# Running a second attention and a second expert layer as one interleaved program

### What does this kernel compute?

```python
xn = _layernorm(x)                                   # b, s = 4, 1024; d = 128
# attention: one projection serves as q, k and v; 16 heads of 8
p = (einsum('bsd,ed->bse', xn, Wv) + bv).reshape(b, s, 16, 8).transpose(0, 2, 1, 3)
scores = einsum('bhqd,bhkd->bhqk', p, p) / sqrt(8)
out = einsum('bhqk,bhkd->bhqd', softmax(scores), p)
attn = einsum('bsd,ed->bse', out.reshape(b, s, 128), Wo) + bo
# experts: 8, of width 256, the best 2 of each token are used
logits = xt @ gate_w.T + gate_b
top_v, top_i = top_k(logits, 2)
h0 = einsum('td,ehd->eth', xt, w0) + b0[:, None, :]
h1 = einsum('td,ehd->eth', xt, w1) + b1[:, None, :]
out_all = einsum('eth,edh->etd', h0 * silu(h1), w2) + b2[:, None, :]
ffn = sum of softmax(top_v) * out_all at top_i       # computed densely, with gates of zero
x = x + attn + ffn
```

### What was edited?

Block 1's attention and experts become one program: in each pair of head groups one expert tile is computed, a hidden half every two steps. Heads lie on row tiles of 32 partitions (24 rows of halves, 2 of maxima), so that the products of two heads use different rows of TensorE; the row layout is built through new tensors in DRAM. Maxima are reduced two banks at a time in every second slot. The scores of both pairs share one pair of banks, and the gate half, the value half, the head projection and the transposes share one bank. The down projection is one f32 product in place of three; the gates come by DMA as broadcasts (issued by ScalarE) and are multiplied on GpSimd. GpSimd splits the up weights before the attention starts; the splits of the down weights and the gates go.

```diff
--- before.py
+++ after.py
...
-    LAG, LAG1 = 3, 4
-    TURN, TURN1 = LAG + 2, LAG1 + 2
-    PROJECT_AT = 11
+    LAG, LAG1 = 3, 2
+    TURN = LAG + 2
+    SUMS_AT, REC_AT, ON_AT, PROJECT_AT, TURN_OUT_AT = 3, 5, 9, 7, 11
     assert 2 * E1 % 4 == 0
     WCH = 4
     GBS = 8
-    MAXIMA = 2 * 4 * HG * (N // TB)
-    CARRY = 16
-    SLOTS, T1, T0 = MAXIMA + 2, CARRY + 3, CARRY + 36
-    PRO, PRO_T0 = MAXIMA - CARRY + 1, 38
+    GBS1 = 4
+    UNITS = 4 * HG * (N // TB)
+    CYCLE = 22
+    TURN_AT = 1
+    CARRY = 8
+    SLOTS = 2 * CYCLE
+    PRO = 2 * CYCLE - CARRY - 1
     SLOTS_END = CARRY + 1
+    T1, T0, PRO_T0 = CARRY + TURN_AT, CARRY + CYCLE + TURN_AT, CYCLE - 1 + TURN_AT
     OD_W = ("od_half0", "od_half1")
-    MR = 3 * HG * DK
+    MR = 3 * DK
...
+        L = [sb("attn1", f"L{i}", [P, N], R32) for i in range(2)]
+        R = [sb("attn1", f"R{i}", [P, N], R32) for i in range(2)]
...
+        def first_unit(pos):
+            return 0 if pos == 0 else 3 * (pos // 2) + (-1 if pos % 2 == 0 else 1)
+        def unit_of(u):
+            return u // (HG * (N // TB)), u // HG % (N // TB), u % HG
         def seq_of(at):
             idx, kind = at
             if kind == "pro":
-                return ("turn", 0, 0) if idx == PRO_T0 else ("max", idx - (idx > PRO_T0), 0)
-            if idx < CARRY:
-                return "max", MAXIMA - CARRY + idx, 0
-            if kind == "end" or idx == T1:
-                return "turn", 1, 0
-            if idx == T0:
-                return "turn", 0, 1
-            return "max", idx - CARRY - (idx > T1) - (idx > T0), 1
-        def slot_bank(at):
-            return bank(4 + (at[0] + (0 if at[1] == "pro" else PRO)) % 3)
+                cycle = idx + (idx >= TURN_AT)
+                half, pos, ahead = cycle // CYCLE, cycle % CYCLE, 0
+            elif idx < CARRY:
+                half, pos, ahead = 1, CYCLE - CARRY + idx, 0
+            elif kind == "end":
+                return "turn", 1, 0, 0
+            else:
+                half, pos, ahead = (idx - CARRY) // CYCLE, (idx - CARRY) % CYCLE, 1
+            if pos == TURN_AT:
+                return ("turn", 1, 0, ahead - 1) if half == 0 else ("turn", 0, 0, ahead)
+            return ("two" if pos % 2 == 0 else "one"), half, first_unit(pos), ahead
...
             def load_lr(g, par):
-                for r, (l, q) in enumerate(((phd, phd), (phd, pld), (pld, phd))):
-                    sp.dma_start(R[par][HG * DK * r:HG * DK * (r + 1), :].bitcast(F32),
-                                 q[bass.ds(g * 32, 32), :]).then_inc(sem["lr"], 16)
-                    for j in range(HG):
-                        rows = slice(HG * DK * r + DK * j, HG * DK * r + DK * j + DK)
-                        sp.dma_start(L[par][rows, j, :].bitcast(F32), l[bass.ds(g * 32 + j * DK, DK), :]).then_inc(sem["lr"], 16)
+                for dst, scratch in ((L, lsc), (R, rsc)):
+                    sp.dma_start(dst[par][:].bitcast(F32), scratch[bass.ds(g * HG, HG), :, :].rearrange("h r n -> (h r) n")
+                                 ).then_inc(sem["lr"], 16)
             def store_halves(b):
                 sp.wait_ge(sem["pl"], nth(b))
                 sp.dma_start(phd[bass.ds(b * P, P), :], PH[:].bitcast(F32)).then_inc(sem["ph_w"], 16)
                 sp.dma_start(pld[bass.ds(b * P, P), :], PL[:].bitcast(F32)).then_inc(sem["ph_w"], 16)
+                sp.wait_ge(sem["ph_w"], b * 32 + 48)
+                for scratch, thirds in ((lsc, (phd, phd, pld)), (rsc, (phd, pld, phd))):
+                    for r, third in enumerate(thirds):
+                        sp.dma_start(scratch[bass.ds(b * (P // DK), P // DK), DK * r:DK * r + DK, :],
+                                     third[bass.ds(b * P, P), :].rearrange("(h d) n -> h d n", d=DK)).then_inc(sem["lr_w"], 16)
...
+                    if body:
+                        sp.wait_ge(sem["av"], g * 16 + AV0)
+                        load_lr(i * 2 + (par + 1), 1 - par)
+                    if par == 0 and not first:
+                        load_heads(i - 1)
+                    maxima(g, 1, par, g * SLOTS + (PRO + (T1 if body else CARRY)))
+                    store_out(g, 0)
+                    if par == 0 and not first:
+                        load_reciprocals(i - 1)
+                    if body:
+                        maxima(i * 2 + (par + 1), 0, 1 - par, g * SLOTS + (PRO + T0))
+                    if par == 1 and not first:
+                        store_tile(i - 1)
+                    store_out(g, 1)
...
+            pool.wait_ge(sem["w2_in"], 16 * 5)
+            pool.tensor_copy(W1H[:], W1R[:]).then_inc(sem["w1_h"], 1)
+            pool.wait_ge(sem["w1_h"], nth())
+            pool.tensor_tensor(W1L[:], W1R[:], W1H[:], ALU.subtract).then_inc(sem["w1_l"], 1)
...
+            def gated(n, p):
+                e = p // 2
+                pool.wait_ge(sem["ah"], nth_free(n * U1, p))
+                if p % 2 == 0:
+                    pool.wait_ge(sem[f"gh{e % GBS1}"], n * (E1 // GBS1 * 16) + 16 * (e // GBS1 + 1))
+                pool.wait_ge(sem["dn1"], nth_free(n * U1, p - 2))
+                pool.tensor_tensor(HF1[p % 2][:], AH[p % 2][:], GB1[e % GBS1][:], ALU.mult).then_inc(sem["hf1"], 1)
...
+                if kind == "two":
+                    nc.vector.tensor_reduce(MX[gp][:, half, u:u + 2], PB[:].rearrange("p (b k) -> p b k", k=TB),
+                                            AX.X, ALU.max).then_inc(sem["red"], 1)
                 else:
-                    e = (g + ahead) * 2 + u
-                    dve.wait_ge(sem["m_w"], e * 32 + 32)
-                    cp(MH[u][:], mb[0:HG * 4, 0:P]).then_inc(sem["mhi"], 1)
-                    dve.wait_ge(sem["mhi"], nth(e))
-                    tt(ML[u][:], mb[0:HG * 4, 0:P], MH[u][:], ALU.subtract).then_inc(sem["red"], 1)
+                    nc.vector.tensor_reduce(MX[gp][:, half, u:u + 1], bank(4), AX.X, ALU.max).then_inc(sem["red"], 1)
...
+            def activated(u0, p):
+                dve.wait_ge(sem["s1"], nth_free(u0, p))
+                dve.wait_ge(sem["hf1"], nth_free(u0, p - 2))
+                dve.wait_ge(sem["h0"], nth_free(u0, p))
+                nc.vector.scalar_tensor_tensor(
+                    out=AH[p % 2][:], in0=bank(5), scalar=COL1[:, 2 + p:3 + p], in1=S1[p % 2][:],
+                    op0=ALU.add, op1=ALU.mult).then_inc(sem["ah"], 1)
...
+                        mine = slots_of(k, kind)
+                        for idx in mine[0:1]:
+                            slot(g * SLOTS + (PRO + idx), (idx, kind), g, par)
+                        if k % 2 == 1:
+                            activated(i * U1, 8 * par + k // 2)
+                        for idx in mine[1:]:
+                            slot(g * SLOTS + (PRO + idx), (idx, kind), g, par)
+                        if not first and par == 0 and k == REC_AT:
+                            reciprocals(i - 1)
+                        if not first and par == 1 and k == PROJECT_AT:
+                            add_heads(i - 1)
+                        if not first and par == 1 and k == TURN_OUT_AT:
+                            finish(i - 1)
...
-                    fn(EX1[(2 * k + pair) % 4][:], (PA, PB)[pair][:], ACT.Exp, scale=SCALE).then_inc(sem["exq"], 1)
+                    fn(EX1[(2 * k + pair) % 4][:], PA[:], ACT.Exp, scale=SCALE).then_inc(sem["exq"], 1)
...
+            def load_gates(n, e):
+                act.dma_start(GB1[e % GBS1][:], gd1[e:e + 1, bass.ds(n * TB, TB)].partition_broadcast(P)
+                              ).then_inc(sem[f"gh{e % GBS1}"], 16)
+            def silu_half(u0, p):
+                act.wait_ge(sem["h1"], nth_free(u0, p))
+                act.wait_ge(sem["ah"], nth_free(u0, p - 2))
+                fn(S1[p % 2][:], bank(5), ACT.Silu, bias=COL1[:, 2 + U1 + p:3 + U1 + p]).then_inc(sem["s1"], 1)
+            def sums_out(n):
+                act.wait_ge(sem["dn1"], nth_free(n * U1, U1 - 1))
+                act.wait_ge(sem["fin"], nth_free(n, -1))
+                fn(Y2[:], bank(6), ACT.Identity, bias=COL1[:, 1:2]).then_inc(sem["y2s"], 1)
+            def two_groups(i, first, last):
+                for par in range(2):
+                    g = i * 2 + par
+                    for k in range(16):
+                        p = 8 * par + k // 2
+                        if k < 15 or par == 0 or not last:
+                            exps(g * 16, k + 1)
+                        if k % 2 == 0:
+                            silu_half(i * U1, p)
+                            e = p // 2 - 2 + GBS1
+                            if p % 2 == 0 and (p >= 4 or not first) and (e < E1 or not last):
+                                act.wait_ge(sem["hf1"], nth_free(i * U1, p - 3))
+                                load_gates(i + e // E1, e % E1)
+                        if k % 8 == 7:
+                            out_half(g, k)
+                        if not first and par == 0 and k == SUMS_AT:
+                            sums_out(i - 1)
...
```

(166 more changed lines are left out.)

334 lines of the change are left out of this document (87 added, 247 removed).

### What did one profiled run look like?

The page is one execution under the profiler, slowest core; times in us unless marked ns, Lnnn a source line. Parts: engine busy times, 40 slices in busy tenths (PEclk is TensorE's granted clock), DMA queues, the critical chain, the costliest instruction groups (busy, mean ns, idle before and its releaser), DMA issues.

```text
span 1847.5 us, 30685 instructions
## 1 busy us (share of the span) xinstructions
PE 1714.0 (93%) x8040; PEld 1094.0 (59%) x8040; DVE 1500.0 (81%) x2845; ACT 1084.1 (59%) x1458; POOL 103.3 (6%) x64
## 2 busy tenths in 40 slices
PE   4686779999999768999999999999999999999999
PEld 3554568767777464555555555555555537777776
DVE  6877689988888877788888888888888838888887
ACT  2222358877777541566666666666666675554544
POOL 0221100000000125000000000000000000000000
PEclk8888889999999866899999999999999999999999
DMA  6000179898898711000000000000000101101000
GB/s 186 9 6 9 36 150 163 173 168 173 167 173 170 167 64 46 25 31 30 30 24 30 30 29 30 30 28 22 21 25 30 30 13 26 25 24 25 18 18 18
DMA packets 89307, 114.15 MB, mean 62 GB/s; under 512 B 34768, under 2 KB 45344, under 8 KB 88880
## 3 DMA queue, kind: packets, MB, share of 16 engines
q1 hardware_dynamic: 89264, 113.65, 27.2%
HBM read 96.48 MB, written 16.52 MB: 61 GB/s over the span
## 4 chain that ended last, share of the span: by engine, by line
PE 60%; DVE 1%; issue 0%; ACT 0%; ACTq 0%
PE PD L1293 14%; PE PC L1307 11%; PE PA L1280 7%; PE PB L1280 7%; PE PD L1307 4%; PE PC L320 2%; PE PA L320 2%; PE PA L322 2%; PE PC L322 2%; PE PB L320 2%; PE PA L321 2%; PE PC L321 2%; PE PB L321 2%; PE PB L322 2%; DVE MX L853 1%; PE PD L1384 1%
## 5 line engine op out<-in xcount | busy, mean ns | idle before, releaser
L853 DVE TENSOR_REDUCE MX<-PC 128x1 f32<-128x512 f32 x704 | 459.1, 682 | 104.0 <-PE PC L1307 104.0
L1042 ACT ACTIVATE EX<-PA 128x1024 f32<-128x1024 f32 x256 | 262.0, 1023 | 283.8 <-PE PA L1280 255.4
L1307 PE MATMUL PC<-R,L 96*128 96x512 f32 x704 | 296.1, 446 | 2.7 <-ACT GTT L1034 2.0
L1293 PE MATMUL PD<-EX,VA 128*32 128x512 f32 x2048 | 273.7, 606 | 0.6 <-ACT EX L1042 0.6
L1042 ACT ACTIVATE EX<-PB 128x1024 f32<-128x1024 f32 x256 | 260.5, 1018 | 0.2 <-PE PB L1280 0.2
L1307 PEld LDWEIGHTS PC<-R,L 96*128 96x128 f32 x704 | 128.4, 193 | 181.5 <-DVE MX L853 163.0
L853 DVE TENSOR_REDUCE MX<-PD 128x1 f32<-128x512 f32 x320 | 217.7, 680 | 19.1 <-PE PD L1307 19.1
L755 DVE TENSOR_TENSOR HF<-SU,GB 128x512 f32<-128x512 f32 x256 | 176.9, 691 | 48.8 <-DMA GB<-gd 27.5
L992 ACT ACTIVATE HH<-HF 128x512 fp32r<-128x512 f32 (+1 forms) x264 | 165.2, 626 | 31.2 <-DVE HF L755 28.1
L735 DVE TENSOR_TENSOR HL<-HF,HH 128x512 fp32r<-128x512 f32 (+1 forms) x264 | 180.4, 684 | 1.0 <-ACT HH L992 0.2
L1082 ACT ACTIVATE S<-PA,COL 128x512 f32<-128x512 f32 x128 | 88.1, 688 | 150.6 <-PE PA L322 150.6
(11 more groups left out here) (250 smaller groups left out, 2691.6 us busy)
## 6 DMA issues: line engine op xcount, KB each, us to landing
GB<-gd SPq DMA_DIRECT2D x512, 128.0 KB, 6.2
od<-OSB SPq DMA_DIRECT2D x32, 256.0 KB, 2.0
R<-phd SPq DMA_DIRECT2D x32, 128.0 KB
L<-phd SPq DMA_DIRECT2D x128, 32.0 KB
WUL_RAW<-in_w_up SPq DMA_DIRECT2D x1, 2080.0 KB, 10.4
X<-in_x SPq DMA_DIRECT2D x4, 512.0 KB, 7.2
W1R<-in_w SPq DMA_DIRECT2D x2, 1024.0 KB, 6.0
phd<-PH SPq DMA_DIRECT2D x4, 512.0 KB, 2.7
```

The lines of the kernel that those rows point to most:

```text
L853: nc.vector.tensor_reduce(MX[gp][:, half, j, c4, h:h + 1], mb, AX.X, ALU.max).then_inc(sem["red"], 1)
L1042: fn(EX1[(2 * k + pair) % 4][:], (PA, PB)[pair][:], ACT.Exp, scale=SCALE).then_inc(sem["exq"], 1)
L1293: last = mm(bank(7)[32 * j:32 * j + 32, :], VA[par][:, kc, j, :], EX1[(2 * k + j // 2) % 4][:, TB * (j % 2):TB * (j % 2) + TB], start=(kc ...
L1307: mm(mb, L[gp][0:MR, j, P * c:P * c + P], R[gp][0:MR, TB * h:TB * h + TB], start=True, stop=True).then_inc(sem["mx"], 1)
```

### How long did it take before?

| | |
|---|---|
| median of 3 runs | 1862.73 us |
| the profiled execution | 1849.35 us, its span 1847.5 us |
| busy: TensorE / its weight loads / VectorE / ScalarE / GpSimd | 93% / 59% / 81% / 59% / 6% |
| block 1's attention, first exponential to last | from about 740 to 1523 us, 783 us |
| block 1's experts, to the end | from 1523 to 1847 us, 324 us |
| busy in 1000 to 1400 us (attention): TensorE, weight loads, VectorE, ScalarE | 400.0, 208.0, 334.3, 261.8 us |
| busy in 1460 to 1847 us (mostly experts): TensorE, weight loads, VectorE, ScalarE | 380.5, 259.2, 298.7, 208.4 us |
| granted TensorE clock | 0.61 of full in 640 to 700 us, 1.00 from 1000 us on |

### What was predicted before the run?

TensorE was to bound the interleaved stage at about 59 us a group: 16 groups take 944 us instead of 1107, 163 less. 1862.7 - 163 + 15 for the uncovered end = 1715 us, 8 in 10 between 1630 and 1800.

### What happened to the run time?

New time over old: 1.285, so slower.

The changed kernel takes 2398.38 us (median of 4 runs, 2379.68 to 2401.71), the kernel before 1863.39 us beside it: a ratio of 1.285 (95% interval 1.279 to 1.292), 535 us slower. The profiled execution took 2397.87 us, its span 2395.7 us.

The account below looks back on a forecast made before the run.

Parts of the forecast that it names:

- ScalarE's sum: Interleaved stage, ScalarE per head group: 32 exponentials of 1.02 us, 8 silus of 0.688 us, 1.2 us of copies, 39 us.
- TensorE's term: Interleaved stage, TensorE per head group: 37 us of attention work plus 21 us for 8 hidden halves, 58 us.
- TensorE's bound: Interleaved stage: TensorE was expected to limit each head group, at about 59 us.
- the 12 us of waits at the weight loads: Old attention stage: TensorE waits about 12 us of each 48.7 us group for maxima, taken as free for expert work.
- the uncovered end: After the interleaved stage: last tile's head loads, reciprocals and output no longer covered by expert work, an estimated 15 us.
- the sum: Whole kernel: 1862.7 us, less 163 us from interleaving attention and experts, plus 15 us at the end, gives 1715 us.
- Double reductions: Maxima on VectorE: 22 a group, estimated at 1.2 us each, where two single ones would be 1.36 us.
- row-tiled pairs: Products of two heads on TensorE: may overlap and save some us, which waits between nearly full engines take back.
- The named way to the slow side: Interleaved stage: single-buffered PSUM hand-overs chain TensorE, ScalarE and VectorE; 71 us a group gives 1905 us; slower had chance 0.06.

### Why was the prediction wrong?

It said 1715 us (1630 to 1800), a head group of 59 us bounded by TensorE, against 1107 us for attention and experts before. Measured were 2398 us and 99.3 us a group. The main cause is that two parts of the change meet: 255 function-table loads on ScalarE, and score and maxima products with 24 or 26 of 128 rows, which together hold TensorE's granted clock at 0.70 (1000 to 1600 us) where it was 1.00. The table crosses the two. The changed kernel (upper left) was run four times, the other five once each; the four runs lie within 22 us of each other.

| score and maxima products | with the 255 table loads | without (Identity for Silu) |
|---|---|---|
| row tiles, as in the change | 2398 us, clock 0.70, 99.3 us a group | 1819 us, 0.99, 64.0 us |
| all 128 rows | 2121 us, 1.00, 82.3 us | 1903 us, 1.00, 68.8 us |
| one row tile for all heads | 2914 us, 0.53, 131.9 us | 2670 us, 0.61, 116.7 us |

All but the upper left leave something of the result out: the silu in the right column, and in the lower two rows the separate heads (all rows add the four heads up, one row tile takes the first head for all). The number of products and the waits between engines are the same in all six.

Of the 683 us that the forecast lacked, the groups have 16 x 40.3 = 645 us, which divide into the table loads' own price (216 us), what the clock adds when loads and few rows meet (about 350 us), and a bound of TensorE that was too low at full clock (80 us). The later start and the longer end have the rest. Point by point:

- **ScalarE's sum left the loads out.** The forecast added up 32 exponentials, 8 silus and the copies to 39 us a group. Between Exp and Silu the table must be changed, 16 times a group and 1.283 us each: 20.5 us more, half as much again. The busy times themselves were right (1023 and 687 ns). In the kernel before the two functions stood in separate stages; the interleaving is what put them side by side. The Trainium skill (ScalarE: Activation LUTs, section Table sets: the hidden batching unit) says that tables come in sets and that calls are to be batched by set. The trace agrees, with 127 and 128 loads where the two alternate, and none in the stage with Identity. The same page of the Trainium skill (section What ACT_TABLE_LOAD costs) gives about 1283 ns for the load and 2.66 us with a drain. The trace shows the 1283 ns and no drain beside it: a load starts 0.03 us after the exponential ahead of it, and the silu 0.01 us after the load. The net price with full rows was 13.5 us a group, less than 20.5, so a part is covered by TensorE's work.
- **TensorE's term was taken at full clock.** The forecast read 0.26 us a product and 1.01 us for the f32 one from stages at clock 1.00 and never asked whether the new mix keeps it. With the row tiles, the loads cost 565 us of stage time instead of the 216 us that they cost with full rows. The difference of about 350 us is an estimate of what the half-clock stretches take, as the excess over adding up the two effects; it is the largest single part of the 535 us. A second estimate points the same way and is somewhat larger: the changed kernel's own windows of 10 us at full clock hold 43.8 matmuls in the mean, which would give 74 us for the 322 matmuls of a group (1945 in 600 us), 26 us less than measured or about 410 us over the stage.
- **Pauses alone do not lower the clock here.** With full rows and all loads TensorE was idle for 13% of the window and stayed at 1.00; with one row tile and no loads it showed no idle time and fell to 0.61. The Trainium skill (TensorE: Matmul & The Clock Gate, section HAM oscillation) puts such falls down to idle gaps of TensorE between bursts. These two runs do not agree with that as the only condition; the row-tiled pair of runs (0.99 without loads, 0.70 with them) agrees that pauses matter too. That each part is needed with the row tiles as changed is measured; what the chip counts is not.
- **TensorE's bound was too low even at full clock.** The forecast held that no engine was full in the old attention stage, though TensorE was busy for 400.0 of 400 us there. It took 37 us for a group's attention work, by taking the 12 us of waits at the weight loads off 48.7, and added 21 us for 8 hidden halves. With the silu replaced by Identity (clock 0.99, TensorE without a gap) a group took 64.0 us. Of the 12 us at most 6 were there to be filled (48.7 + 21 - 64.0). And these 64.0 us have the gain of the paired row tiles in them; with full rows, whose pairs do not overlap so, it was 68.8 us, and 48.7 + 21 - 68.8 leaves 1 us. A weight load that waits can stand beside the matmul ahead of it, and its wait is then not idle time of the array. So 5 us a group were missing in the forecast, 80 us in all.
- **Start and end.** 15 us were put down for the uncovered end; it is 27 us, of which two series of eight transfer issues take 5.1 and 5.3 us. The first value product comes 31 us later than before (17 us in the run with Identity), which the sum did not have. In both, 10.5 us of it come from the work ahead of the first value product, where products alternate with the double reductions on one pair of banks (7.4 us) and with the exponentials on another (3.0 us); the rest lies before the first reduction (20 and 6 us) and was not taken apart.
- **What was right.** Double reductions were estimated at 1.2 us and take 1.22; row-tiled pairs overlap (mostly 0.50 us, against 0.63 to 0.73 with full rows) and save 4.8 us a group as long as the clock holds.
- **The named way to the slow side.** This was a chain of hand-overs through single banks, with the gain gone above 68 us a group and 1905 us at 71 (its own sum gives 1907). By itself it is not the cause: with all single banks in place and no loads a group takes 64.0 us, with ScalarE waiting 236 of 600 us for scores and no gap on TensorE. But it is through the shared pair of score banks that a table load holds TensorE up: the next scores wait for the exponential behind the load. How much the loads would cost with two pairs of banks was not run.

Without the loads the kernel took 1.8% less than the one before (1819 against 1853 us beside it, one run each, and with the silu left out). Left open are how an activation from Exp's own table would do in its place, whether the maxima or the score products weigh more in the clock, whether overlap or the turn of different rows holds it, and what quantity the clock follows. The variants also change the numbers that are multiplied: the maxima products with full rows got x in place of the projection, and Identity changes what the down projection gets. That this matters for the clock was not tested apart.

### What carries over to other kernels?

Before two stages are interleaved, list the activation functions of each: where they need different tables, every change of function becomes a load on ScalarE (here 1.283 us, 16 times a group). Products that use few of TensorE's rows can cost more than they save: here they brought the clock to half for stretches, and the value products beside them slowed too (a median of 1061 ns, against 617 where the clock held). Test a row-tiled layout by the granted clock in windows of 10 us; a stage's mean of 0.70 was made of stretches at 1.00 and at 0.50. A wait shown at a weight load need not be free TensorE time: of 12 us a group at most 6 could be filled. Take what a second stage may use from the idle time shown at the matmuls.

### What did the runs show of the hardware that was not expected?

With products of 24 and 26 rows from one row tile, TensorE was busy for all of 600 us and was granted 0.61 of its clock, with 131 of 185 windows of 10 us at half speed (0.53, and 99% busy, with the table loads); with the same number of products over 128 rows it was 1.00, even at 87% busy. The same few rows on four different row tiles, overlapping in pairs, kept 0.99 without pauses and 0.70 with the table loads. Each change of activation function between Exp and Silu loaded a table for 1283 ns, in either direction; Identity among the exponentials loaded none.
